# A first convolution from one matmul and VectorE taps, softplus by channel halves, and D*u seeded in PSUM by ScalarE

### What does this kernel compute?

```python
x1 = einsum('ed,bld->bel', in_proj_w, ctx)
u = silu(causal_depthwise_conv(x1, conv_w, 4 taps) + conv_b)
dt_lo, Bm, Cm = split(einsum('ke,bel->bkl', x_proj_w, u))
delta = softplus(dt_proj_w @ dt_lo + dt_proj_b)
A = -exp(A_log)
for t in range(L):
    state = state * exp(delta_t * A) + (delta_t * u_t) * B_t
    y_t = sum over states (state * C_t)
y = (y + D * u) * silu(layernorm(x))
x = x + y
x = x + ffn(layernorm(x))
```

### What does the change do?

The first unit (layer 0, batch 0) is computed in another way. Its convolution is one matmul with the projection alone, and VectorE applies the four taps by shifted multiply-adds on the result. Its softplus and delta*u are made for each channel half, with the two halves copied to `spread` by separate DMAs, and B and C are copied to `bcrep` by DMAs that GpSimd issues. The first product with B is made by VectorE. The input DMAs are ordered anew and `par` comes in two parts. TensorE multiplies a matrix of ones into `yps` at the start. For every pass, D*u is written to `yps` by ScalarE ahead of the sums instead of being added by a matmul. The second unit's Silu is made from Tanh, its delta chain moves from GpSimd to VectorE, the two GpSimd products of the last pass move to VectorE, and all slots are set anew.

```diff
-                  (0, 0, 1, 1))
+                  (0, 0, 0, 0))
-BY_TANH = {2, 3, 4}
+BY_TANH = {1, 2, 3, 4}
...
+            def first_fill(h, g):
+                sync.wait_ge(first_du, 2 * (h + 1))
+                for i in range(NM):
+                    sync.dma_start(spread[GC * i:GC * (i + 1), g, :, h, :], val[GC * g:GC * (g + 1), :, h, 0:L])\
+                        .then_inc((spread_in, spread_half)[h][g], 16)
+
+            store_bc(0)
+            for g in range(NG):
+                first_fill(0, g)
+            store_bc(1)
+            for g in range(NG):
+                first_fill(1, g)
+            load_rep(1)
...
+            def keep_warm(n):
+                pe.wait_ge(first_ones, 1)
+                for _ in range(n):
+                    nc.tensor.matmul(yps[:, 0, :], ones[:, 0:P], ones[:], start=True, stop=True)
...
+            def open_sums():
+                for h in range(HV):
+                    last = nc.tensor.matmul(yps[:, h, :], ones[:, 0:P], ones[:], start=(h == 0), stop=(h == HV - 1),
+                                            skip_group_check=True)
+                last.then_inc(y_opened, 1)
...
             def conv(i, h):
                 lay, b0, nb = UNITS[i]
+                if i == 0:
+                    pe.wait_ge(in_ctx0, 16)
+                    pe.wait_ge(in_proj, 16)
+                    ps = claim(("conv", i, h))
+                    done(nc.tensor.matmul(ps[:, 0:L], inp[:, h, :], ctxt[:, 0, DC - 1:], start=True, stop=True),
+                         ("conv", i, h))
+                    return
...
             def sum_half(p, h):
-                lay, b = ORDER[p]
-                n = 2 * p + h
+                n, k = HV * p + h, step_of(p)
                 if n == 0:
-                    pe.wait_ge(diag_made, 1)
-                if n >= 1:
+                    pe.wait_ge(in_par1, 16)
+                pe.wait_ge(y_seeded, HV * (p + 1))
+                if h:
                     pe.wait_ge(y_gated, n)
-                at, k = L * b + begin(p), step_of(p)
-                nc.tensor.matmul(yps[:, h, 0:k], ddiag[:, lay * HV + h, :], u[:, lay, h, at:at + k],
-                                 start=True, stop=False, skip_group_check=True)
...
+            def seed_y(p):
+                lay, b = ORDER[p]
+                at, k = L * b + begin(p), step_of(p)
+                act.wait_ge(y_opened, 1)
+                act.wait_ge(in_par, 16)
+                if p:
+                    act.wait_ge(y_gated, HV * p)
+                for h in range(HV):
+                    wait_read(act, ("conv", unit_of(p), h))
+                    nc.scalar.activation(yps[:, h, 0:k], u[:, lay, h, at:at + k], ACT.Copy, scale=chan[:, lay, h, 2:3])\
+                        .then_inc(y_seeded, 1)
...
-                            nc.scalar.preload_act_table_set("exp_and_others")
+                            nc.scalar.preload_act_table_set("natural_log_exp_and_others")
...
+            def conv_taps(h):
+                ps = full(dve, ("conv", 0, h))
+                dve.wait_ge(in_par, 16)
+                t = th[:, h, 0, :]
+                nc.vector.tensor_scalar(t, ps[:, 0:L], cw0[:, h, DC - 1:DC], None, ALU.mult).then_inc(taps_step, 1)
+                for d in range(1, DC):
+                    dve.wait_ge(taps_step, (DC - 1) * h + d)
+                    ins = nc.vector.scalar_tensor_tensor(out=t[:, d:], in0=ps[:, 0:L - d], scalar=cw0[:, h, DC - 1 - d:DC - d],
+                                                         in1=t[:, d:], op0=ALU.mult, op1=ALU.add)
+                    if d < DC - 1:
+                        ins.then_inc(taps_step, 1)
+                free(ins, ("conv", 0, h))
...
+            def first_product():
+                dve.wait_ge(spread_in[0], 16 * NM)
+                dve.wait_ge(first_rep[0], 16 * NM)
+                nc.vector.tensor_tensor(ring[:, 0], spread[:, 0, 1, 0, :].unsqueeze(1).to_broadcast([P, NM, L]),
+                                        rows_bc(0, 0), ALU.mult).then_inc(first_times_b, 1)
...
+            def load_first_rep(q):
+                pool.wait_ge(bc_stored, 16)
+                for i in range(NM):
+                    src = bc_rows[0, :, 0:L].rearrange("(q m i) l -> i q m l", q=2, i=NM)[i:i + 1, q]
+                    pool.dma_start(bcrep[GC * i:GC * (i + 1), 0, q], src.to_broadcast([GC, NM, L]))\
+                        .then_inc(first_rep[q], 16)
```

More of the change, by code:

```diff
@@ new lines @@
+    "conv_taps": (-160, -137),
+    "a_exp": (-125,),
+    "make_a": (-95,),
+    "conv": (-148, -138, -91, -55, -48, -5, 10, 29, 31, 38),
+    "conv_silu": (-148, -148, -118, -97, -30, 19, 32, 41, 53, 55),
+    "conv_u": (-88, -83, -24, 16, 44, 46, 62, 65),
+    "project_x": (-136, -23, 4, 179, 266),
+    "keep_x": (-148, -72, 30, 182, 294),
+    "project_dt": (-114, -22, 45, 179, 288),
+    "first_abs": (-147, -144),
+    "dt_abs": (8, 67, 196, 314),
+    "first_exp": (-147, -128),
+    "dt_exp": (20, 67, 198, 315),
@@ new lines @@
+    "dt_more": (20, 73, 204, 315),
+    "first_ln": (-129, -125),
+    "dt_ln": (22, 92, 213, 325),
+    "first_pos": (-116, -108),
+    "first_lost": (-115, -71),
+    "lost": (28, 49, 192, 323),
+    "log": (30, 73, 203, 337),
+    "first_delta": (-114, -64),
+    "delta": (38, 74, 210, 339),
+    "delta_u": (43, 81, 227, 342),
+    "times_b": (-80, -73, -58, -30, -30, -7, 17, 24, 24, 35, 35, 42, 52, 55, 56, 94, 114, 117, 125, 133, 140, 141,
[3 rows of a table added]
+    "c_pool": (-32, -30, -30, -30, -30, 17, 17, 24, 24, 24, 24, 24, 24, 24, 101, 101, 142, 142, 144, 144, 144, 164,
[3 rows of a table added]
@@ new lines @@
+    "seed_y": (33, 78, 136, 238, 293, 340, 422, 465, 534),
+    "sum_half": (35, 49, 113, 116, 172, 185, 231, 254, 274, 313, 345, 384, 431, 449, 484, 508, 565, 670),
+    "gate_y": (61, 69, 113, 137, 181, 192, 244, 267, 308, 325, 373, 390, 440, 449, 491, 514, 645, 667),
+    "gate_stats": (-128, 155, 213, 235, 420, 477),
+    "gate_aggr": (-100, 162, 218, 238, 423, 478),
+    "gate_power": (-119, 146, 207, 239, 431, 487),
+    "gate_silu": (-76, 180, 230, 263, 436, 487),
+    "turn_y": (52, 148, 191, 254, 315, 398, 458, 530, 690),
@@ new lines @@
+    "add_y": (72, 140, 194, 269, 329, 403, 463, 525, 668),
+    "ffn_stats": (74, 142, 197, 269, 333, 406, 463, 532, 685),
+    "ffn_aggr": (74, 143, 198, 269, 335, 407, 465, 551, 695),
+    "ffn_power": (47, 136, 182, 272, 335, 401, 482, 680, 782),
+    "ffn_norm": (83, 150, 206, 279, 343, 412, 473, 555, 695),
+    "turn_x": (59, 157, 210, 263, 325, 413, 462, 560, 712),
+    "keep_xt": (89, 150, 214, 285, 347, 417, 478, 571, 714),
+    "route": (212, 269, 463, 587, 740),
+    "top2": (221, 288, 478, 579, 725),
@@ new lines @@
+    "turn_h": (225, 249, 251, 252, 257, 283, 304, 313, 319, 343, 363, 370, 493, 498, 520, 532, 538, 541, 603, 666,
+               683, 765, 777, 793),
+    "keep_h": (244, 254, 262, 266, 276, 306, 321, 325, 326, 361, 362, 366, 503, 508, 518, 525, 542, 545, 646, 686,
+               709, 753, 762, 777),
+    "down": (142, 148, 202, 205, 257, 290, 322, 394, 401, 406, 459, 461, 536, 543, 690, 802),
+    "add_down": (148, 212, 282, 317, 353, 404, 417, 476, 537, 658, 725, 785),
+    "scale_taps": (-130, -106),
@@ L202 @@
+    "first_rep": (-144, -75),
 }
 PARAM, NPAR = {}, 0
-for name, n in (("chan", 6 * HV), ("xpr", 2 * HV * (DR + 2 * DS)), ("aneg", 2 * BP * NM), ("sely", GC), ("idn", P),
-                ("sml", NE), ("rw", KX * NE)):
+for name, n in (("chan", 6 * HV), ("cw0", HV * DC), ("xpr", 2 * HV * (DR + 2 * DS)), ("aneg", 2 * BP * NM), ("sely", GC),
+                ("idn", P), ("sml", NE), ("rw", KX * NE)):
     PARAM[name] = (NPAR, n)
     NPAR += n
+NPAR0 = PARAM["aneg"][0]
 def indices(kind):
     units, passes = range(len(UNITS)), range(NPASS)
-    if kind in ("make_a", "constants"):
+    if kind in ("a_exp", "make_a"):
@@ L215, in indices @@
         return [(0,)]
+    if kind == "scale_taps":
+        return [(0,), (1,)]
+    if kind == "conv_taps":
+        return [(0, h) for h in range(HV)]
+    if kind.startswith("first_"):
+        return [(h,) for h in range(2)]
     if kind in ("conv", "conv_silu", "conv_u"):
         return [(i, h) for i in units for h in range(HV) if kind != "conv_u" or i in BY_TANH]
-    if kind in ("project_x", "keep_x", "project_dt", "dt_abs", "dt_exp", "dt_more", "dt_ln", "lost", "log", "delta", "delta_u"):
+    if kind in ("project_x", "keep_x", "project_dt"):
@@ L219, in indices @@
         return [(i,) for i in units]
+    if kind in ("dt_abs", "dt_exp", "dt_more", "dt_ln", "lost", "log", "delta", "delta_u"):
+        return [(i,) for i in units[1:]]
     if kind in ("gate_stats", "gate_aggr", "gate_power", "gate_silu"):
@@ L259 @@
 SLOTS = range(min(AT), max(AT) + 1)
-READER = {"conv": "conv_silu", "project_x": "keep_x", "project_dt": "dt_more", "turn_y": "add_y", "turn_x": "keep_xt",
+READER = {"conv": "conv_u", "project_x": "keep_x", "turn_y": "add_y", "turn_x": "keep_xt",
```

(128 more changed lines are left out.)

177 lines of the change are left out of this document (70 added, 107 removed), and 14 rows, old and new, of tables (C_ON_POOL, SLOT).

### What does the profiler show before the change?

How to read it: one execution, slowest core, us unless ns; L and a number is a source line. 1 busy time by engine, 2 the same in 40 slices (tenths; PEclk the granted TensorE clock), 3 DMA queues, 4 the chain that set the end, 5 groups by cost and what they waited for, 6 DMA issues and landing times.

```text
span 370.1 us, 5591 instructions
## 1 busy us (share of the span) xinstructions
PE 321.7 (87%) x1732; PEld 220.1 (59%) x1732; DVE 285.1 (77%) x405; ACT 254.1 (69%) x541; POOL 276.0 (75%) x212
## 2 busy tenths in 40 slices
PE   1839699459879999788999999999999999999996
PEld 1524233237667657345664667778777766786765
DVE  1182969989998967999989859899897869994230
ACT  2398997987655996987747786675495687653341
POOL 0108999999999999599877999999999455440201
PEclk9988789959999999999999999999999999999999
DMA  7259746964873622018524430455130113000000
GB/s 240 100 150 229 307 115 150 311 262 105 193 141 78 149 66 57 0 26 199 109 66 108 105 83 0 115 121 107 29 73 15 29 30 86 30 15 3 28 2 14
DMA packets 33438, 37.44 MB, mean 101 GB/s; under 512 B 3288, under 2 KB 31896, under 8 KB 32640
## 3 DMA queue, kind: packets, MB, share of 16 engines
q1 hardware_dynamic: 33120, 36.81, 38.2%
q10 hardware_dynamic: 288, 0.26, 0.2%
HBM read 18.97 MB, written 1.31 MB: 55 GB/s over the span
## 4 chain that ended last, share of the span: by engine, by line
PE 60%; POOL 19%; issue 7%; DVE 6%; ACT 3%; DMA 3%; SPq 1%; POOLq 0%; ACTq 0%; DVEq 0%
PE gen L700 13%; PE gen L695 12%; POOL ring L1172 10%; PE gen L731 9%; PE gen L720 7%; PE yps L649 5%; PE hp L700 3%; POOL ring L1185 3%; PE gen L612 2%; PE gen L711 2%; DMA hid<-in_proj_t 2%; POOL val L513 2%; POOL val L517 2%; PE hp L731 1%; PE yps L644 1%
## 5 line engine op out<-in xcount | busy, mean ns | idle before, releaser
L1172 POOL TENSOR_TENSOR ring<-spread,bcrep 128x1024 f32<-128x1024 f32 (+2 forms) x72 | 151.4, 2119 | 5.1 <-DMA spread<-val 5.1
L846 ACT ACTIVATE hp<-spread,par 128x256 f32<-128x256 f32 (+2 forms) x288 | 115.3, 442 | 21.2 <-DVE ring L985 15.5
L978 DVE TENSOR_TENSOR_SCAN hp<-hp,ring 128x1024 f32<-128x1024 f32 (+2 forms) x52 | 101.9, 1960 | 2.0 <-ACT hp L846 1.2
L700 PE MATMUL gen<-w,xnt 128*128 128x352 f32 x216 | 71.6, 470 | 5.5 <-DVE th L1042 2.4
L700 PEld LDWEIGHTS gen<-w,xnt 128*128 128x128 f32 x216 | 38.4, 190 | 30.8 <-DVE th L1042 6.3
L1192 POOL TENSOR_TENSOR hid<-th,upc 128x352 f32<-128x352 f32 (+1 forms) x25 | 26.2, 1054 | 39.0 <-ACT th L891 13.8
L985 DVE TENSOR_TENSOR ring<-hp,bcrep 128x1024 f32<-128x1024 f32 (+1 forms) x52 | 54.7, 1051 | 0.7
L978 DVE TENSOR_TENSOR_SCAN ring<-hp,ring 128x1024 f32<-128x1024 f32 x20 | 45.7, 2283 | 8.9 <-ACT hp L846 8.5
L1185 POOL TENSOR_TENSOR ring<-ring,bcrep 128x1024 f32<-128x1024 f32 x20 | 47.0, 2357 | 1.0 <-DVE ring L978 1.0
L612 PE MATMUL gen<-ctxt,hid 128*128 128x512 f32 (+1 forms) x72 | 33.8, 631 | 11.8 <-DVE hid L1108 8.2
L893 ACT ACTIVATE th<-gen 128x352 f32<-128x352 f32 (+1 forms) x42 | 21.4, 509 | 22.8 <-PE gen L700 13.2
(11 more groups left out here) (120 smaller groups left out, 419.9 us busy)
## 6 DMA issues: line engine op xcount, KB each, us to landing
spread<-val SPq DMA_DIRECT2D x112, 128.0 KB, 2.4
bcrep<-bc_rows SPq DMA_DIRECT2D x32, 256.0 KB, 6.6
w<-w_t SPq DMA_DIRECT2D x3, 1408.0 KB, 8.9
spread<-val SPq DMA_DIRECT2D x32, 64.0 KB, 2.0
xs<-x SPq DMA_DIRECT2D x2, 512.0 KB, 7.4
wg<-w_gate_t SPq DMA_DIRECT2D x1, 1024.0 KB, 5.3
wu<-w_up_t SPq DMA_DIRECT2D x1, 1024.0 KB, 7.2
wd<-w_down_t SPq DMA_DIRECT2D x1, 1024.0 KB, 9.4
```

The lines of the kernel that those rows point to most:

```text
L700: last = nc.tensor.matmul(ps[:, 0:EC], tokens(p)[:, k, i * P:(i + 1) * P], w[:, k, EC * c:EC * (c + 1)], start=(k == 0), stop=(k == KX - 1))
L846: ins = nc.scalar.activation(states(hp[k % 2][:], p, n)[:, m, :], spread[:, g, 0, h, 0:n], ACT.Exp, scale=aneg[:, a:a + 1])
L978: nc.vector.tensor_tensor_scan(by_b if c_on_pool(k) else tile, tile, by_b, 0.0, ALU.mult, ALU.add)\
L1172: ins = nc.gpsimd.tensor_tensor(to, spread[:, g, 1, h, 0:n].unsqueeze(1).to_broadcast([P, NM, n]), rows_bc(p, 0), ALU.mult)
```

### How fast was the old version?

| | |
|---|---|
| median of 3 runs | 370.45 us (370.4 to 373.81) |
| the profiled execution's own time | 371.93 us |
| span of its profile | 370.1 us |
| TensorE matmul busy | 321.7 us (87%) |
| VectorE busy | 285.1 us (77%) |
| GpSimd busy | 276.0 us (75%) |
| ScalarE busy | 254.1 us (69%) |
| chain of waits, by engine | TensorE 60%, GpSimd 19%, issue 7%, VectorE 6%, ScalarE 3%, DMA 3% |

### What did the forecast say?

The prediction took start-up and GpSimd to bound the kernel until about 107 us, then almost wholly TensorE. Start 8 us plus TensorE 7 us made 15, of which 13 were kept: 357.5 us, between 351 and 366.

### Did it help?

Slower: a run takes 2.2% more time than it did.

The changed kernel took 380.56 us (median of 4 runs, 377.72 to 381.44); the kernel before, in the same comparison, 370.42 us. The ratio is 1.0224 (95% interval 1.0183 to 1.0266): slower by 2.2%. This is the ratio on record of the fast runs, and not that of the two medians, which lie 10.1 us (2.7%) apart. The profiled execution took 379.95 us, with a span of 378.1 us.

The account below looks back on a forecast made before the run.

Parts of the forecast that it names:

- the sum: Whole kernel: 8 us from the start plus 7 us from TensorE would be 15 us, of which 13 were kept.
- 8 us at the start: Before the first product with B: 4.7 us from input transfer and convolution, 3 to 4 us from softplus and filling by halves.
- The input transfer, the convolution and softplus by halves: Start-up: transfer and first convolution 8.2 us instead of 12.9; softplus and filling by halves another 3 to 4 us.
- the smaller transfer: Start-up: the input transfer, no longer waiting for the broadcast taps, estimated at 3 us; it was 6.15 us before.
- TensorE loses 7 us of D*u: TensorE's stretch: 36 D*u matmul instructions go, at 0.22 us each, at most 8 us, about 7 as eight are half as wide.
- almost wholly TensorE: Chain of waits from about 107 us on: TensorE sets the limit, busy for 321.7 us of 370.1.
- GpSimd loses 5 us of its chain: Second batch: four GpSimd steps of about 1.27 us go, 5 us, helping only until TensorE takes over.
- The strongest way to the other side: ScalarE stalls at seeds, 1 us in each of nine passes, delaying decays and scans: about 372 us; no separate chance given.

### Why was the prediction wrong?

The forecast was 357.5 us; measured were 380.56 us, against 370.42 before.

- **Main cause of the measured outcome.** The change moved the three feed-forward weights and half of x, 3.5 MB, from well ahead of the second pass's copies of delta and delta*u to just ahead of them, on the same DMA queue. The list of changes ahead of the prediction says only that the input transfers are ordered anew. The copies took 4.6 to 11.9 us to land instead of 2.3, GpSimd stood idle for 9.1 us, and the second pass's first product started at 68.3 us instead of 61.2, although the copies were issued 1.8 us sooner. With the weights issued 8 to 13 us sooner, among the first pass's copies, and the half of x behind the second pass's copies, the changed kernel took 371.25 us beside 371.22 for the kernel before (ratio 1.0005, 0.9977 to 1.0033): all of the slowdown gone. With all of them issued behind the second pass's copies it took 376.48 us: the third pass's B and C, behind them, were stored at 89.7 us instead of 80.2, and GpSimd waited 4.3 us for the copies behind those. The Trainium skill, "DMA: Bandwidth & Descriptors", section "Queues, rings and completion order", says that each DMA engine takes the descriptors of one queue in ring order. The landing times do not show this by themselves: the first of the copies landed at 59.8 us, ahead of the last weight at 66.3. Whether the order on the queue or the load of the DMA engines (busy for a share of 0.99 from 48 to 54.8 us) held the copies up was not separated; both come from transfers that are unfinished when the copies are issued.
- **The step that failed is the sum: that what is gained at the start counts in the time.** The prediction took 8 us at the start and 7 us on TensorE, and kept 13 of the 15. It listed what the change removes from the chain, and put the new order of the transfers at nothing without asking when they would run and what would be queued behind them; that term measured 9.3 us (380.56 us, against 371.25 with the weights and x issued elsewhere). The trace of before held the data: weights issued at 34.25 us, copies at 56.61. And without this loss the gain was still nothing instead of 13 us, as the next points show.
- **The input transfer, the convolution and softplus by halves: near in total, not in every term.** Eight us were forecast before the first product and 7.2 us came, 30.23 to 23.06 us. The estimate of 3 us for the smaller transfer held (2.5 and 2.7 us), but TensorE was on sixteen instructions on ones, a term that the prediction left out, until the first convolution at 6.50 us; the convolution with its Silu was done 3.8 us sooner (11.65 against 15.43 us) and not 4.7. From there to the first product 3.4 us were gained, where 3 to 4 were forecast.
- **The lead did not last.** Only 4.0 us were left at the first scan, which had to wait for ScalarE's decays, begun at 28.85 us, and 1.8 us at the issue of the second pass's copies. Even with the transfers moved out of the way, the second pass's first product came 4.1 us sooner than before and the third pass's 1.4 us, and the time was the same. In the kernel before GpSimd was busy for 63.03 of the 64 us from 30 to 94; in the changed kernel with the transfers moved for 54.65, so it began sooner, had less to do and spent the difference waiting, most of all for scans on VectorE, which was full from 40 to 60 us (19.66 of 20). This is read from traces; no run isolates it, and what takes up the rest in the later passes stays open.
- **TensorE loses 7 us of D*u: mis-sized.** Leaving the matmuls out of the kernel before, with nothing in their place, took 8.1 us of TensorE's busy time and 3.4 us of the kernel's time (ratio 0.9923, 0.9882 to 0.9965). In the changed kernel with the transfers moved, putting the matmuls back in place of ScalarE's seeds, its writes of D*u to `yps`, made no difference (ratio to the kernel before 1.0013, against 1.0005 with the seeds). So the term was worth 3.4 us in the kernel before, and nothing that shows in the changed one. The prediction read "almost wholly TensorE" from the chain of waits; but between 220 and 260 us GpSimd was busy for 39.78 of 40 us in the kernel before, beside TensorE's 38.51. The chain names one engine where two are full.
- **GpSimd loses 5 us of its chain: it did not reach the end.** In the changed kernel GpSimd waited for a scan for 6.9 us in the first pass instead. Still the move of the second unit's delta chain to VectorE pays, for another reason: with the transfers moved and the chain back on GpSimd, behind a wait for a scan of 3.5 us, it put off the second pass's copies by 8.15 us, and the time rose from 371.25 to 378.81 us.
- **The strongest way to the other side: the right side by the wrong cause.** It was ScalarE stalled by the seeds, at about 372 us; that the time lies on that side is luck. In the changed kernel ScalarE waited 1.9 us for all 18 seeds together, and with the transfers moved, D*u by matmuls in their place changed nothing.
- **TensorE's clock.** From 60 to 100 us, where TensorE was busy for 20.85 us instead of 30.00, the granted clock was 0.70 in the changed kernel and 0.87 before. With the transfers moved it was 0.79, and the kernel took as long as the kernel before. What the clock costs by itself was not separated.

### What carries over to other kernels?

When a change reorders DMA issues, list for every large transfer what is issued behind it on the same queue before it has landed, and who waits for that; here 3 MB cost nothing 15 to 22 us ahead of the copies, and 3.5 MB 7 to 14 us ahead cost 9.3 us of kernel time. Follow a lead from step to step (first product, first scan, next pass's copies, next pass's first product) before adding it to the sum. And before pricing the relief of the engine that the chain names, look in the table of stretches for a second engine that is full in the same ones.

### What did the runs show of the hardware?

A VectorE operation on two SBUF operands took longer beside a GpSimd operation, by up to 1.98 us of the 2.3 us that such a GpSimd operation lasts. In the changed kernel the steps of 128x512 that made delta took 1.99 and 2.66 us beside GpSimd's products, and 0.68 us with GpSimd idle; GpSimd's two products took 5.13 us together, where two took 4.67 elsewhere in the same kernel. VectorE's and GpSimd's timelines of that kernel:

```profile
43.05 1.99 DVE L524 TENSOR_TENSOR val<-mag,val 128x512 f32<-128x512 f32 x1
45.15 2.66 DVE L529 TENSOR_TENSOR val<-val 128x512 f32<-128x512 f32 x1
...
51.19 0.68 DVE L535 TENSOR_TENSOR val<-val,pos 128x512 f32<-128x512 f32 x1
```

```profile
42.13 5.13 POOL L1314 TENSOR_TENSOR ring<-spread,bcrep 128x1024 f32<-128x1024 f32 x2
54.15 2.72 POOL L1329 TENSOR_TENSOR ring<-ring,bcrep 128x1024 f32<-128x1024 f32 x1 [6.90 <-DVE ring L1068]
```

With the transfers issued early, the second of the two slow steps fell into a pause of GpSimd and took 0.69 us. Scans, with one operand in PSUM, took 2.3 us either way. The Trainium skill, "SBUF — State Buffer", section "SBUF: two separate sides", describes an exclusive lock on a port pair that VectorE's operations with two SBUF inputs share with GpSimd; these durations agree with it.
